# A four-layer GNN and mixer kernel: the place of one marker that says when bias rows are loaded

## The chip, the cores and the metric

The kernel runs on one core of a Trainium2 chip. The metric is the device time of one execution in microseconds. Each comparison is made between kernels run on the same chip.

## What is computed

The input is a table of 1250 nodes by 512 features and 20000 edges. Four layers follow one another, each a graph convolution, a mixer and a feed-forward or expert network, all added to a residual. The change touches the mixer of layer 0, which has two inner layers (`DEPTH` is 2). Each computes, on the whole table:

```
y = layernorm(x, ln1_g[i], ln1_b[i])
q, k, v = y @ Wq[i] + bq[i], y @ Wk[i] + bk[i], y @ Wv[i] + bv[i]
...                                   # linear attention over 8 heads gives o
x = x + o @ Wo[i] + bo[i]
y = layernorm(x, ln2_g[i], ln2_b[i])
h = gelu(y @ W1[i] + b1[i])           # 512 -> 2048
x = x + h @ W2[i] + b2[i]             # 2048 -> 512
```

Here `W1` is 512 by 2048 and `W2` 2048 by 512. The rows `bv`, `bo` and `b2` are vectors of 512 numbers that are added to every node.

## The kernel before

**Weights.** Every 512 by 512 weight block is a unit. The program uses 47 of them, in a fixed order, in two slots of SBUF (`UNIT_SLOTS`). In the first inner layer they are 1 `Wk`, 2 `Wv`, 3 `Wq`, 4 `Wo`, and then `W1` and `W2` cut into four blocks, b = 0 to 3: units 5 and 6, 7 and 8, 9 and 10, 11 and 12. The second inner layer has units 13 to 24 in the same order, so that block b = 1 is there units 19 and 20.

A unit arrives in four quarters of 256 KB. SP loads a quarter in f32 into one of two raw slots (`raw`, L2775), and GpSimd splits it into a high and a low f16 part with three instructions (L2588, L2590, L2592). A raw slot is free for the next load once its quarter is split. GpSimd starts on a unit when TensorE has finished with the unit two before, which held the same slot. TensorE waits for all four quarters of its unit ahead of each GEMM.

**Expert weights.** The same two raw slots and the same GpSimd instructions also prepare the expert weights of the later layers: after the quarters of units 6 to 11 and 18 to 25 come four expert quarters each (L2804; `SPLIT_AFTER`), after units 4, 5, 16 and 17 thirty-six. They are stored in DRAM (L2730).

**Rows.** The 18 bias rows and small tables pass through two SBUF slots (`row_slots`). SP loads row j when row j - 2 has been released by the engine that read it (`row_release`, a wait on a semaphore of VectorE). Where in SP's program that load stands is set by `row_pos`: the TensorE program calls `uses_row()`, which emits no instruction and notes how many units have been taken so far. SP's program is a loop over the units u; behind the quarters of unit u it places the load of row j when `row_pos[j - 2] + 1 <= u`, and then the expert quarters that belong to u. The queue is executed in order, and a wait holds up all that stands behind it.

**The four blocks.** For each b, TensorE computes `h` transposed (`gemm_T`, L492, or by chunks L460 for b = 0), 12 PSUM banks of 12 matmuls; ScalarE applies bias and Gelu and writes the high part (L1326, L1327), VectorE the low part (L1752). Then TensorE computes `h @ W2` (`gemm_N`, L506, 120 matmuls in 10 banks), which VectorE adds to the stream (L1805). In block b = 1, VectorE also adds the row `b2` of the inner layer to the ten tiles of the stream, one addition (`row_to`, L1772) behind each of the first ten low parts; the release of that row is the end of the tenth addition. Row 3 of the list is `b20` (first inner layer), row 5 is `bo1`; row 6 is `b21` and row 8 `L0sb2`. The names in the rows below: `ps` is a PSUM bank, `ARENA` the working memory, `AT` where split expert quarters are staged.

```
while rows_sent < len(ROWS) and row_pos[rows_sent - ROW_SLOTS] + 1 <= u:
    load_row(rows_sent)
    rows_sent += 1
```

Of the kernel before, what the change touches and what calls it, by code (L numbers as in the profile page):

```python
# [84 lines left out]
def build(nc, x_in, src_in, dst_in, units_in, moe_in, be1_in, cols_in, rows_in, eb_in, gb2_in, proj_in, out):  # L85
    ctx = ExitStack()
    with ctx:
# [5 lines left out]
        def sem(name):  # L93
            if name not in sems:
                sems[name] = ctx.enter_context(nc.semaphore(name))
            return sems[name]
# [41 lines left out]
        def nat(buf, t, a=0, b=D):  # L138
            return buf[0:R, t * D + a:t * D + b]
# [231 lines left out]
        def _(pe):  # L371
# [4 lines left out]
            def left(ring):  # L376

                log = given[ring]
                if len(log) < len(RING[ring]):
                    return sem("ident"), 1  # L380
                before, value = log[len(log) - len(RING[ring])]
                return sem(before), value

            def bank(ring, name):

                log = given[ring]
                promised[name] = promised.get(name, 0) + 1
                log.append((name, promised[name]))
                return PS[RING[ring][(len(log) - 1) % len(RING[ring])]]

            def loaded(is_raw=False):

                n = unit_is_raw.count(is_raw)
                return (sem(f"unit_raw{n % 2}"), 16 * (n // 2 + 1)) if is_raw else (sem("quarter_split"), KC * (n + 1))

            def unit(is_raw=False):

                u = len(unit_release)
                unit_release.append(None)
                unit_is_raw.append(is_raw)  # L400
                slot = units[:, u % UNIT_SLOTS, :]
                if is_raw:
                    return u, slot.rearrange("p (k n) -> p k n", k=KC)
                return u, slot.bitcast(F16).rearrange("p (g k n) -> p g k n", g=2, k=KC)

            def free(u, ring):
                unit_release[u] = (f"filled_{ring}", len(given[ring]))
# [23 lines left out]
            def transposed_chunk(src, src_name, name, c):  # L431

                t0, nt = CH[c]
                pe.wait_ge(sem(src_name), s.more(src_name, nt))
                for k in range(KC):
                    pe.wait_ge(*left("act"))
                    o = bank("act", name)
                    for j in range(nt):
                        ins = pe.transpose(o[:, j * R:(j + 1) * R], src(t0 + j, k * 128, (k + 1) * 128), ident[0:R, 0:R])  # L439
                    ins.then_inc(sem("filled_act"), 1)  # L440

            def by_chunks(operand, use, lows, waits=(KC, KC, KC)):

                for c in range(len(CH)):
                    operand(c)
                    if c:
                        pe.wait_ge(sem(lows), s.more(lows, waits[c - 1]))
                        use(c - 1)
                pe.wait_ge(sem(lows), s.more(lows, waits[-1]))
                use(len(CH) - 1)  # L450

            def gemm_T_chunk(w, b, name, c, n_oc=4):

                t0, nt = CH[c]
                steps = [(k, g, h) for k in range(KC) for g, h in PARTS]
                for oc in range(n_oc):
                    pe.wait_ge(*left("act"))
                    o = bank("act", name)
                    for i, (k, g, h) in enumerate(steps):
                        ins = pe.matmul(o[:, 0:nt * R], w[:, g, k, oc * 128:(oc + 1) * 128], th(b, h, k, t0, nt), start=(i == 0), stop=(i == len(steps) - 1))  # L460
                    ins.then_inc(sem("filled_act"), 1)
# [12 lines left out]
            def gemm_T(terms, name, n_oc=4, direct=False, by_chunk=False, between=None):  # L474


                order = [(oc, c) for c in CH for oc in range(n_oc)] if by_chunk else [(oc, c) for oc in range(n_oc) for c in CH]
                for i_bank, (oc, (t0, nt)) in enumerate(order):
                    if i_bank == 3 and between:
                        between()  # L480
                    for _, _, n in terms:
                        if oc == 0 and n and not (between and by_chunk and t0):
                            if direct:
                                pe.wait_ge(sem("lo_D"), s.more("lo_D", n))
                            else:
                                pe.wait_ge(sem("lo_T"), s.more("lo_T", n))
                    pe.wait_ge(*left("act"))
                    o = bank("act", name)
                    steps = [(w[:, g, k, oc * 128:(oc + 1) * 128], th(b, h, k, t0, nt))
                             for w, b, _ in terms for k in range(KC) for g, h in PARTS]  # L490
                    for i, (wt, mv_) in enumerate(steps):
                        ins = pe.matmul(o[:, 0:nt * R], wt, mv_, start=(i == 0), stop=(i == len(steps) - 1))  # L492
                    ins.then_inc(sem("filled_act"), 1)

            def gemm_N(srcT, w, name, ks=range(KC), by_chunk=False, between=None, waits=(KC, KC, KC)):

                steps = [(k, g, h) for k in ks for g, h in PARTS]
                for t in range(T):
                    if between:
                        between(t)  # L500
                    if by_chunk and t in CHUNK_STARTS:
                        pe.wait_ge(sem("lo_T"), s.more("lo_T", waits[CHUNK_STARTS.index(t)]))
                    pe.wait_ge(*left("dve"))
                    o = bank("dve", name)
                    for i, (k, g, h) in enumerate(steps):
                        ins = pe.matmul(o[0:R, :], th(srcT, h, k, t, 1), w(k, g), start=(i == 0), stop=(i == len(steps) - 1))  # L506
                    ins.then_inc(sem("filled_dve"), 1)

            def uses_row():
                row_pos.append(len(unit_release))  # L510
# [175 lines left out]
            for dep in range(2):  # L686
# [92 lines left out]
                for b in range(4):  # L779
                    pe.wait_ge(*loaded())  # L780
                    u, w = unit()
                    if b == 0:
                        by_chunks(lambda c: transposed_chunk(lambda t, a, b: nat(Y, t, a, b), "y", "yT", c),
                                  lambda c: gemm_T_chunk(w, "YT", "hT", c), "lo_T", (KC, KC, 2 * KC))
                    else:
                        gemm_T([(w, "YT", 0)], "hT", by_chunk=True)
                    free(u, "act")
                    pe.wait_ge(*loaded())
                    u, w = unit()
                    if b == 1:  # L790
                        uses_row()
                    gemm_N("Q", lambda k, g: w[:, g, k, :], "read_dve", by_chunk=True, waits=(0, KC, KC) if b == 0 else (KC, KC, KC))
                    free(u, "dve")

# [2110 lines left out]
```

## Time and profile before

| | |
|---|---|
| time, median of 3 runs | 3232.83 us (3224.84 to 3234.21) |
| profiled execution, its own time | 3232.83 us |
| its span | 3230.8 us |
| TensorE matmul busy | 2791.9 us, 86% |
| GpSimd busy | 1197.5 us, 37% |
| mean granted TensorE clock | 0.922 |

The span is what the profile covers; the execution's own time is 2.0 us more. Busy shares are means over all stages. The rows below are mostly of the timeline: each row is one instruction, or several alike merged, with its start from the start of the span, its length, its engine, its line and its operands; where the engine was idle before it, brackets give that time and what ended it. For SP's queue, a merged row of three issues runs from the start of the first to the end of the last.

### The profile page before, as it was taken

The numbers are of one execution on the slowest core, as the hardware profiler recorded it, in microseconds if no ns is written. First come the engines' busy times: TensorE is split into PE (matmuls) and PEld (weight loads), VectorE is DVE, ScalarE is ACT, GpSimd is POOL, SyncE is SP. The second block draws the span as 40 slices with busy tenths as digits, with TensorE's granted clock in tenths as the row PEclk, the third lists the DMA queues.
The fourth block names the chain that finished last, engine by engine and source line by source line (L and its number), as shares of the span: only waits on it lengthen the run. The fifth ranks groups of instructions, "written<-read, shape, count | busy, mean of one in ns | idle before, by whom it ended". The sixth has DMA issues, their size and how long they took to land. (4 is left out here: it accounts for less than half of the span.)

```text
span 3230.8 us, 45745 instructions
## 1 busy us (share of the span) xinstructions
PE 2791.9 (86%) x16779; PEld 1782.6 (55%) x16779; DVE 1695.1 (52%) x3399; ACT 1070.7 (33%) x2432; POOL 1197.5 (37%) x1445
## 2 busy tenths in 40 slices
PE   8997989899988989989996865999699968579874
PEld 4654567565556756555554544777446645345553
DVE  8865668543565854366625545222247356551544
ACT  3243326423332641321313322444232225320132
POOL 2030677676367757842402221111004216400042
PEclk9998989899998999989997986999899979888887
DMA  2001345433144533431100004999801039700198
GB/s 62 1 27 53 114 149 156 131 105 108 40 125 141 166 109 116 126 92 40 43 1 26 27 28 159 417 415 416 288 7 41 23 147 334 236 22 1 32 349 275
DMA packets 163938, 415.31 MB, mean 129 GB/s; under 512 B 23931, under 2 KB 75675, under 8 KB 140236
## 3 DMA queue, kind: packets, MB, share of 16 engines
q1 hardware_dynamic: 149213, 362.10, 33.1%
q0 software_dynamic: 12960, 42.48, 3.4%
q10 hardware_dynamic: 1555, 7.95, 1.0%
q8 instruction: 130, 2.13, 0.3%
q14 instruction: 80, 0.66, 0.1%
HBM read 325.37 MB, written 87.09 MB: 128 GB/s over the span
## 5 line engine op out<-in xcount | busy, mean ns | idle before, releaser
L2588 POOL TENSOR_SCALAR raw<-raw 128x512 f32<-128x512 f32 x380 | 272.6, 717 | 1144.3 <-PE ps L492 310.3
L506 PE MATMUL ps<-units,ARENA 128*125 128x512 f16 x2160 | 474.4, 381 | 1.6 <-DVE ARENA L1805 1.2
L1752 DVE TENSOR_TENSOR ARENA<-tmp,ARENA 128x500 f16<-128x500 f32 (+3 forms) x289 | 207.3, 721 | 382.7 <-ACT ARENA L1327 201.6
L492 PE MATMUL ps<-ARENA,units 128*128 128x500 f16 (+1 forms) x2160 | 390.4, 343 | 2.0 <-DVE ARENA L2477 2.0
L506 PEld LDWEIGHTS ps<-units,ARENA 128*125 128x125 f16 x2160 | 290.8, 137 | 180.5 <-DVE X L2299 16.5
L492 PEld LDWEIGHTS ps<-ARENA,units 128*128 128x128 f16 x2160 | 211.9, 98 | 180.3 <-issue 9.4
L1326 ACT ACTIVATE tmp<-ps,cols 128x500 f32<-128x500 f32 (+1 forms) x204 | 130.1, 638 | 380.8 <-PE ps L492 339.7
L2592 POOL TENSOR_TENSOR AT<-raw,AT 128x512 f16<-128x512 f32 x200 | 239.5, 1198 | 17.0
L2592 POOL TENSOR_TENSOR units<-raw,units 128x512 f16<-128x512 f32 x180 | 221.5, 1231 | 15.3
L2636 POOL DMA_INDIRECT ARENA<-rows_d,proj x81 | 80.5, 993 | 388.7 <-DVE ARENA L2107 362.7
L2641 POOL DMA_INDIRECT picks_d<-ARENA,proj x81 | 82.1, 1013 | 344.4 <-DVE ARENA L2147 344.4
L439 PE MATMUL ps<-ident,ARENA 125*128 125x125 f32 x400 | 76.7, 343 | 147.7 <-issue 65.1
L946 PE MATMUL ps<-ARENA 128*128 128x128 f16 x3240 | 192.5, 221 | 0.0
L946 PEld LDWEIGHTS ps<-ARENA 128*128 128x128 f16 x3240 | 188.2, 99 | 1.4 <-DVE ARENA L2138 0.5
L661 PE MATMUL ps<-proj,ARENA 128*125 128x512 f32 x320 | 172.9, 632 | 17.9 <-ACT ARENA L1507 10.7
L961 PE MATMUL ps<-ARENA 128*128 128x512 f16 x810 | 184.2, 380 | 0.0
L471 PE MATMUL ps<-units,ARENA 128*125 128x512 f16 x720 | 161.4, 386 | 0.0
L460 PE MATMUL ps<-ARENA,units 128*128 128x500 f16 (+1 forms) x792 | 150.0, 352 | 3.5 <-ACT ARENA L1327 3.5
L439 PEld LDWEIGHTS ps<-ident,ARENA 125*128 125x128 f32 x400 | 57.8, 177 | 166.9 <-issue 80.1
L1540 ACT ACTIVATE tmp<-ps,proj 128x128 f32<-128x128 f32 x270 | 108.1, 401 | 118.9 <-PE ps L946 81.8
L1805 DVE SCALAR_TENSOR_TENSOR ARENA<-ps,ARENA 125x512 f32<-125x512 f32 x100 | 69.0, 690 | 137.1 <-PE ps L506 112.6
L2590 POOL CAST AT<-raw 128x512 f16<-128x512 f32 x200 | 130.7, 654 | 12.8
(439 smaller groups left out, 4854.9 us busy)
## 6 DMA issues: line engine op xcount, KB each, us to landing
ARENA<-split_d SPq DMA_DIRECT2D x135, 1024.0 KB
raw<-in_moe SPq DMA_DIRECT2D x200, 256.0 KB, 3.1
split_d<-AT SPq DMA_DIRECT2D x200, 256.0 KB, 2.5
raw<-in_units SPq DMA_DIRECT2D x180, 256.0 KB, 2.5
ARENA<-split_d SPq DMA_DIRECT2D x27, 1280.0 KB
rows_d<-ARENA SPq DMA_DIRECT2D x6, 896.0 KB
ARENA<-picks_d SPq DMA_DIRECT2D x6, 896.0 KB
ARENA<-picks_d ACTq DMA_DIRECT2D x6, 896.0 KB
```

The source lines that it names most:

```text
L439: ins = pe.transpose(o[:, j * R:(j + 1) * R], src(t0 + j, k * 128, (k + 1) * 128), ident[0:R, 0:R])
L460: ins = pe.matmul(o[:, 0:nt * R], w[:, g, k, oc * 128:(oc + 1) * 128], th(b, h, k, t0, nt), start=(i == 0), stop=(i == len(steps) - 1))
L471: ins = pe.matmul(o[0:R, :], th(srcT, h, k, t, 1), w[:, g, k, :], start=(i == 0), stop=(i == len(steps) - 1))
L492: ins = pe.matmul(o[:, 0:nt * R], wt, mv_, start=(i == 0), stop=(i == len(steps) - 1))
L506: ins = pe.matmul(o[0:R, :], th(srcT, h, k, t, 1), w(k, g), start=(i == 0), stop=(i == len(steps) - 1))
L661: return pe.matmul(o[0:R, :], tr(buf, hp, t, 1), proj[:, dep, :], start=True, stop=True)
L946: ins = pe.matmul(o[:, oc * B:(oc + 1) * B], w1[:, gw, kk, oc * 128:(oc + 1) * 128], tile_T[g % 2][:, h, kk, :], start=(i == 0), stop=(i = ...
L961: ins = pe.matmul(o[:, :], tile_H[(g - 1) % 2][:, h, b * KC + kk, :], w2[:, gw, kk, :], start=False, stop=(b == halves - 1 and i == len(st ...
L1752: tt(lo, tmp[:, staged[0] % STAGES, 0:width], hi, ALU.subtract).then_inc(sem("lo_T"), s.one("lo_T"))
L2588: pool.tensor_scalar(r, r, WEIGHT_SCALE, 1.0, ALU.mult, ALU.mult).then_inc(sem("pool_step"), 1)
L2590: pool.tensor_copy(hi, r).then_inc(sem("pool_step"), 1)
L2592: pool.tensor_tensor(lo, r, hi, ALU.subtract).then_inc(sem(name), 1)
```

## The change

The call of `uses_row()` that stands for the row `b2` moves from the second GEMM of block b = 1 to the first GEMM of block b = 0.

```
@@ -780,6 +780,7 @@
                     pe.wait_ge(*loaded())
                     u, w = unit()
                     if b == 0:
+                        uses_row()
                         by_chunks(lambda c: transposed_chunk(lambda t, a, b: nat(Y, t, a, b), "y", "yT", c),
                                   lambda c: gemm_T_chunk(w, "YT", "hT", c), "lo_T", (KC, KC, 2 * KC))
                     else:
@@ -787,8 +788,6 @@
                     free(u, "act")
                     pe.wait_ge(*loaded())
                     u, w = unit()
-                    if b == 1:
-                        uses_row()
                     gemm_N("Q", lambda k, g: w[:, g, k, :], "read_dve", by_chunk=True, waits=(0, KC, KC) if b == 0 else (KC, KC, KC))
                     free(u, "dve")
```

The count noted becomes 6 instead of 9 in the first inner layer, and 18 instead of 21 in the second. On TensorE, VectorE, ScalarE and GpSimd the instructions and their order are the same. On SP two loads stand elsewhere. In SP's program before, the row load of the first inner layer (`bo1`, the only `row_slots` row) stands behind the quarters of unit 10:

```order
L2730 DMA split_d<-AT 256x1x512 [waits staged_split]
L2775 DMA raw<-in_units 128x512
L2775 DMA raw<-in_units 128x512 [waits quarter_split] x2
L2708 DMA row_slots<-in_rows 125x512 [waits dve_step]
L2804 DMA raw<-in_moe 128x512 [waits quarter_split] x2
L2730 DMA split_d<-AT 256x1x512 [waits staged_split]
L2804 DMA raw<-in_moe 128x512
```

In SP's program of the change it stands behind the quarters of unit 7, with the expert quarters that follow unit 7, and the first quarter of unit 8 (last row), behind it (lines are one lower there):

```order
L2774 DMA raw<-in_units 128x512
L2774 DMA raw<-in_units 128x512 [waits quarter_split] x2
L2707 DMA row_slots<-in_rows 125x512 [waits dve_step]
L2803 DMA raw<-in_moe 128x512 [waits quarter_split] x2
L2729 DMA split_d<-AT 256x1x512 [waits staged_split]
L2803 DMA raw<-in_moe 128x512
L2729 DMA split_d<-AT 256x1x512 [waits staged_split]
L2803 DMA raw<-in_moe 128x512
L2729 DMA split_d<-AT 256x1x512 [waits staged_split]
L2774 DMA raw<-in_units 128x512
```

The load moved up past three cycles of unit and expert quarters, and its wait for VectorE (`dve_step`) with it. The load of `L0sb2` moves in the same way in the second inner layer, from behind unit 22 to behind unit 19.

## Rows read from the trace of the kernel before

**Rows 1.** The page's engine totals: busy us, share of the span, instructions.
```profile
PE 2791.9 (86%) x16779; PEld 1782.6 (55%) x16779; DVE 1695.1 (52%) x3399; ACT 1070.7 (33%) x2432; POOL 1197.5 (37%) x1445
```

**Rows 2.** Timeline of TensorE, blocks 1 to 3: start us, us, engine, line, what.
```profile
678.59 25.55 PE L492 MATMUL ps<-ARENA,units 128*128 128x500 f16 x144
703.97 26.06 PE L506 MATMUL ps<-units,ARENA 128*125 128x512 f16 x120
...
781.15 25.55 PE L492 MATMUL ps<-ARENA,units 128*128 128x500 f16 x144
...
1264.15 26.06 PE L506 MATMUL ps<-units,ARENA 128*125 128x512 f16 x120
```

**Rows 3.** Busy us by engine in block 1's first GEMM, then clock, DMA share.
```profile
678.70:704.00 25.30, 25.30 (x146) 13.96 (x144) 19.12 (x19) 12.46 (x22) 22.71 (x23) 1.00 0.29 87
```

**Rows 4.** Timeline of GpSimd, splits of units 7, 8, 9 and experts between.
```profile
661.92 1.16 POOL L2592 TENSOR_TENSOR units<-raw,units 128x512 f16<-128x512 f32 x1
663.31 0.62 POOL L2588 TENSOR_SCALAR raw<-raw 128x512 f32<-128x512 f32 x1 [0.23 <-DMA raw<-in_moe]
...
673.72 1.16 POOL L2592 TENSOR_TENSOR AT<-raw,AT 128x512 f16<-128x512 f32 x1
...
690.05 1.16 POOL L2592 TENSOR_TENSOR units<-raw,units 128x512 f16<-128x512 f32 x1
...
695.86 1.16 POOL L2588 TENSOR_SCALAR raw<-raw 128x512 f32<-128x512 f32 x1 [1.09 <-DMA raw<-in_moe]
...
706.82 0.82 POOL L2588 TENSOR_SCALAR raw<-raw 128x512 f32<-128x512 f32 x1 [0.98 <-DMA raw<-in_units]
...
716.38 1.16 POOL L2592 TENSOR_TENSOR units<-raw,units 128x512 f16<-128x512 f32 x1
717.67 0.62 POOL L2588 TENSOR_SCALAR raw<-raw 128x512 f32<-128x512 f32 x1
...
741.05 1.16 POOL L2592 TENSOR_TENSOR units<-raw,units 128x512 f16<-128x512 f32 x1
```

**Rows 5.** Timeline of SP's queue: start us, us of issue, line, transfer.
```profile
637.87 20.51 SPq L2775 DMA_DIRECT2D raw<-in_units  x3
660.60 2.83 SPq L2804 DMA_DIRECT2D raw<-in_moe  x2
...
736.74 0.33 SPq L2708 DMA_DIRECT2D row_slots<-in_rows  x1
```

**Rows 6.** Timeline of VectorE, row additions (L1772) and low parts (L1752).
```profile
695.86 0.69 DVE L1772 TENSOR_TENSOR ARENA<-ARENA,row_slots 125x512 f32<-125x512 f32 x1
...
701.41 1.64 DVE L1772 TENSOR_TENSOR ARENA<-ARENA,row_slots 125x512 f32<-125x512 f32 x1
...
706.03 0.68 DVE L1772 TENSOR_TENSOR ARENA<-ARENA,row_slots 125x512 f32<-125x512 f32 x1
...
805.04 0.42 DVE L1752 TENSOR_TENSOR ARENA<-tmp,ARENA 128x250 f16<-128x250 f32 x1 [0.86 <-ACT ARENA L1327]
...
1031.10 11.46 DVE L1772 TENSOR_TENSOR ARENA<-ARENA,row_slots 125x512 f32<-125x512 f32 x10
...
1265.76 0.68 DVE L1772 TENSOR_TENSOR ARENA<-ARENA,row_slots 125x512 f32<-125x512 f32 x1
```

**Rows 7.** Timeline of TensorE around two pauses, with idle time in brackets.
```profile
571.59 1.45 PE L439 MATMUL ps<-ident,ARENA 125*128 125x125 f32 x12
...
576.75 10.53 PE L471 MATMUL ps<-units,ARENA 128*125 128x512 f16 x48
...
592.99 0.68 PE L439 MATMUL ps<-ident,ARENA 125*128 125x125 f32 x2 [5.08 <-DVE ARENA L1792]
593.46 18.11 PE L471 MATMUL ps<-units,ARENA 128*125 128x512 f16 x72
...
1940.17 2.73 PE L439 MATMUL ps<-ident,ARENA 125*128 125x125 f32 x12 [26.15 <-issue]
```

**Rows 8.** Busy us by engine after the first of these pauses, then clock.
```profile
593.40:597.40 4.00, 4.00 (x12) 2.23 (x11) 0.60 (x2) 0.38 (x1) 3.12 (x4) 0.50 0.48 132
```

More of the change, by code:

```diff
@@ L782, in _ @@
                     if b == 0:
+                        uses_row()
                         by_chunks(lambda c: transposed_chunk(lambda t, a, b: nat(Y, t, a, b), "y", "yT", c),
@@ L789, in _ @@
                     u, w = unit()
-                    if b == 1:
-                        uses_row()
                     gemm_N("Q", lambda k, g: w[:, g, k, :], "read_dve", by_chunk=True, waits=(0, KC, KC) if b == 0 else (KC, KC, KC))
```

## The prediction

> **What bounds the kernel now.** I read the page first: TensorE is busy 86% of the span, GpSimd 37%, and no other engine is above 52% [rows 1]. An average like that says nothing about the one stage that the change touches, so I went to TensorE in order of time through the four feed-forward blocks of the first mixer layer [rows 2]. There GEMM follows GEMM, each of 120 or 144 matmuls in 25.6 to 26.1 us, with no idle time printed before any of them, and the table of the stretch of the second block's first GEMM shows the granted clock at 1.00 and TensorE busy for all of it [rows 3]. So a microsecond by which a weight unit is late there is a microsecond of the kernel, and what has to be read is the chain that makes the units ready.
>
> That chain is SP loads a quarter into one of two raw slots, GpSimd splits it in three instructions, SP loads the next one. GpSimd finishes the split of unit 8 (the second half of block b = 1) at 690.05 + 1.16 = 691.2 and TensorE begins with it at 703.97 [rows 2, 4]: a lead of 12.8 us. The lead is half a GEMM, no more, because a unit's slot only comes free when TensorE is done with the unit two before.
>
> **The change part by part.** The added call records a position, and the only consumer of that position is SP's program. No instruction appears or goes, on any engine; on SP two row loads (bo1 in the first layer, L0sb2 in the second) move up by three units, from behind the raw loads of unit 10 (22) to behind those of unit 7 (19). Each keeps its wait: its slot must have been released by VectorE, and the release of the first is the end of the tenth addition of row b20, done inside block b = 1.
>
> In the kernel before, SP reached that load at 736.74 and issued it in 0.33 us [rows 5], while the tenth addition had ended at 706.03 + 0.68 = 706.7 [rows 6]: the wait cost nothing. Now SP reaches it when the last raw load of unit 7 is out, at 637.87 + 20.51 = 658.4 [rows 5], 48 us ahead of that release. SP executes in order, so behind the waiting load stand the four expert-weight quarters that follow unit 7 (the first went out at 660.60 before), then the four quarters of unit 8, which TensorE wants at 703.97. GpSimd splits in the same order and has nothing to work on. There is no deadlock in it: the additions need block b = 1's first GEMM, whose unit 7 is already loaded.
>
> Step 1, when the release comes. In the trace it is 706.7, on a VectorE slowed by GpSimd: the additions take up to 1.64 us in this stretch (701.41), yet 0.69 for the one that started at 695.86, as GpSimd came out of a wait of 1.09 us for a transfer; GpSimd's own instruction that started with it took 1.16 instead of 0.62 [rows 4, 6]. Now GpSimd is silent from 661.92 + 1.16 = 663.1 on. Without that drag the tenth low-part subtraction would start as in block b = 3, where GpSimd had finished: 805.04 for a GEMM that started at 781.15, an offset of 23.9 [rows 2, 6]. From 678.59 that is 702.5; plus 0.42 for it and 0.69 for the addition, 703.6. Bounds: 703.5 and 706.7. I take 703.6, since GpSimd's silence is certain. Here the Trainium skill has a rule, "SBUF — State Buffer", section "SBUF: two separate sides" (and "Who interferes with whom"): a VectorE instruction with two SBUF inputs and a GpSimd instruction that reads SBUF exclude each other, and the later one waits for the whole of the other. By that rule the addition (two inputs in SBUF) runs at its bare length as soon as GpSimd rests, and the release falls at 703.6; were the spread of lengths due to something else, it would be 706.7 and each layer 3.1 us dearer. The rows bear the rule out so far.
>
> Step 2, from the release to a ready unit 8. SP issues the row (0.33 us), then the first expert quarter; from issue to the start of its split took 660.60 to 663.31, 2.7 us [rows 5, 4]. With 0.1 us for the wake-up (my estimate, as no row shows it alone) the first split starts at 703.6 + 3.1 = 706.7. Four expert quarters took 663.31 to 674.9 (673.72 + 1.16), 11.6 us; then a gap of about 0.7 us (706.82 is 1.0 after the split before it); then four unit quarters, 706.82 to 717.5, 10.7 us [rows 4]. Together 23.0 us. The same eight quarters in the busiest stretch, 717.67 to 741.05 + 1.16, took 24.5 [rows 4]; without any gap the first sum would be 22.3. These are the bounds. So unit 8 is ready at 706.7 + 23.0 = 729.7, and TensorE, which was to start at 703.97, starts at about 729.8: 25.8 us late.
>
> Step 3, the clock. After a pause of 5.08 us ahead of 592.99 the granted clock was 0.50 from 593.4 to 597.4, and 72 matmuls of 512 columns took 18.11 us, where 48 of the same at full clock took 10.53, that is 15.8 for 72: 2.3 us lost [rows 7, 8]. After a pause of 26.15 us twelve transposes took 2.73 us, against 1.45 for the twelve at 571.59 [rows 7], the ratio of 1.2 to 2.4 GHz. The pause here is of that length, so I charge 2.3 us; bounds nothing and 2.5.
>
> Step 4, what is late next. With unit 8 ready, GpSimd goes on to four expert quarters and unit 9, 23 to 24.5 us, while the GEMM with unit 8 takes 26.1 + 2.3. Unit 9 arrives 4 us ahead, and each later cycle adds about 1 us to the lead until the slots limit it again. No second pause. The removal of the loads at their old places gives back 0.33 us of SP, off the path.
>
> The second layer repeats it: the tenth addition of b21 starts at 1265.76, the GEMM that unit 20 feeds at 1264.15 [rows 2, 6]: 1.6 us apart, where the first layer has 706.03 - 703.97 = 2.1. So I take the same pause twice. Nothing after the second layer runs by a clock of its own: the expert-weight staging keeps its place relative to TensorE, and the delay is carried to the end.
>
> Sum: (25.8 + 2.3) x 2 = 56.2 us. The profiled execution took 3232.83 us (span 3230.8 and 2.0 around it), which is also the median, so 3232.8 + 56.2 = 3289.0. Bounds per layer: low 703.5 + 3.1 + 22.3 + 0.1 - 703.97 = 25.0 without a clock loss; high 706.7 + 3.1 + 24.5 + 0.1 - 703.97 + 2.5 = 32.9. Twice that is 50.0 to 65.8.
>
> **The rivals.** (a) Not slower. The wait is already met when SP gets there, or the 12.8 us of lead swallow it; the row merely comes earlier. It decides at a release of about 703.97 - 26.1 = 677.8: earlier than that, and unit 8 is in time. The row bo1 is first read at 1031.10 [rows 6], 294 us after its load before, so even the earliest load gains nothing: 3232.8. The Trainium skill, "DMA: Bandwidth & Descriptors", section "Rules for kernel authors", advises to issue a DMA early and to wait for it late; taken alone it would put the change here, at 3232.8. Against it stands a release at 703.6, since even the first addition needs the GEMM that begins at 678.59. (b) Dearer: GpSimd does not win its lead back, and units 9 to 11 are late too. For it: under load a cycle took 24.5 us against a GEMM of 25.6, a margin of 1.1. Against it: the first cold GEMM lends 2.3. It would add some 2 us to each of two GEMMs a layer: 3289 + 8 = 3297. (c) Half: only one layer pays, or a later wait on something other than TensorE swallows one of the pauses. For it: TensorE has long waits in later stages (26.15 us ahead of 1940.17 [rows 7]), so not all of the span is bound by it. Against it: by the program, what it waits for there depends on the output of the mixer, so it moves with the last GEMM. 3232.8 + 28.1 = 3261.
>
> **How the numbers follow.** The forecast has 0.84, (b) 0.06, (c) 0.05, (a) 0.04, and 0.01 for a gain that I can name no mechanism for. The predicted time is the forecast's, 3289. The range: the fastest run before, 3224.84, plus 50.0 gives 3275; the slowest, 3234.21, plus 65.8 gives 3300, and 3305 with most of (b). About 0.3%, 10 us, is what a measurement can tell from no change. Slower by more: 0.84 + 0.06 + 0.05 = 0.95; within it 0.04; faster 0.01.
>
> **What would show it.** In the profile after: SP's row load at about 703.6 instead of 736.74, with the slot release by VectorE named as its releaser and a wait of some 45 us; GpSimd idle from 663 to 707 and waiting for a transfer of expert weights; the additions of b20 at 0.68 to 0.69 us each; a TensorE pause of 24 to 29 us ahead of the GEMM with unit 8, put down to GpSimd's split, and a granted clock of 0.50 at its start; no idle time ahead of the following GEMMs; the same in the second layer. The forecast fails if the release comes ahead of 678, if unit 8's split does not start after it, or if the pauses are there and the span is not longer by their sum.

## The result and the profile after

| | before | after |
|---|---|---|
| median of the runs | 3229.32 us (3224.84 to 3234.21, 4 runs) | 3281.01 us (3273.92 to 3289.95, 4 runs) |
| ratio, 95% interval | 1 | 1.0162 (1.0128 to 1.0196) |
| profiled execution, its span | 3230.8 us | 3293.6 us |
| TensorE matmul busy | 2791.9 us | 2804.8 us |
| GpSimd busy | 1197.5 us | 1182.0 us |
| mean granted clock | 0.922 | 0.910 |

The changed kernel is slower by 52 us (41 to 63). Each answer below is of its profiled execution. The first one shows TensorE in order of time, in both inner layers, from the first GEMM of block b = 1 on. The columns are start, length, engine, line, what, and in brackets the idle time before it and what ended it.

```profile
675.43 25.55 PE L492 MATMUL ps<-ARENA,units 128*128 128x500 f16 x144
728.95 27.55 PE L506 MATMUL ps<-units,ARENA 128*125 128x512 f16 x120 [27.97 <-POOL units L2591]
756.33 25.55 PE L492 MATMUL ps<-ARENA,units 128*128 128x500 f16 x144
781.71 26.06 PE L506 MATMUL ps<-units,ARENA 128*125 128x512 f16 x120
...
1266.28 25.55 PE L492 MATMUL ps<-ARENA,units 128*128 128x500 f16 x144
1320.10 28.91 PE L506 MATMUL ps<-units,ARENA 128*125 128x512 f16 x120 [28.27 <-POOL units L2591]
1348.85 25.55 PE L492 MATMUL ps<-ARENA,units 128*128 128x500 f16 x144
1374.23 26.06 PE L506 MATMUL ps<-units,ARENA 128*125 128x512 f16 x120
```

Against [rows 2], where the GEMM with unit 8 follows at once, there is a pause of 27.97 us ahead of it, ended by GpSimd's split, and one of 28.27 us in the second layer. The GEMMs behind it follow without a pause.

The cost can be read without the rest of the program, from the start of the GEMM with unit 7 (19) to the start of the one with unit 10 (22). In the kernel before, the rows that this needs beside those of [rows 2] are:

```profile
755.25 26.06 PE L506 MATMUL ps<-units,ARENA 128*125 128x512 f16 x120
...
1238.77 25.55 PE L492 MATMUL ps<-ARENA,units 128*128 128x500 f16 x144
...
1315.44 26.06 PE L506 MATMUL ps<-units,ARENA 128*125 128x512 f16 x120
```

In the first layer the distance is 781.71 - 675.43 = 106.28 us here and 755.25 - 678.59 = 76.66 before, which is 29.6 us more. In the second it is 1374.23 - 1266.28 = 107.95 here and 1315.44 - 1238.77 = 76.67 before, 31.3 us more. Together that is 60.9 us. I call this the local cost below.

SP's queue at the same place, to be held against [rows 5]:

```profile
633.95 21.26 SPq L2774 DMA_DIRECT2D raw<-in_units  x3
700.37 0.28 SPq L2707 DMA_DIRECT2D row_slots<-in_rows  x1
700.69 0.82 SPq L2803 DMA_DIRECT2D raw<-in_moe  x2
```

The last quarter of unit 7 went out at 655.2; then nothing until the row load at 700.37. The profile's list of waits (waiting line, its releaser, us in total, times, the longest) has SP's two waits, and names VectorE's row addition as the releaser:

```profile
SPq L2707 <- DVE ARENA L1771: 90.3, 2, 45.1
```

GpSimd, which splits what SP loads, against [rows 4]:

```profile
658.88 1.16 POOL L2591 TENSOR_TENSOR units<-raw,units 128x512 f16<-128x512 f32 x1
705.85 0.62 POOL L2587 TENSOR_SCALAR raw<-raw 128x512 f32<-128x512 f32 x1 [45.81 <-DMA raw<-in_moe]
...
708.35 0.62 POOL L2587 TENSOR_SCALAR raw<-raw 128x512 f32<-128x512 f32 x1
...
716.02 1.15 POOL L2591 TENSOR_TENSOR AT<-raw,AT 128x512 f16<-128x512 f32 x1
718.85 0.62 POOL L2587 TENSOR_SCALAR raw<-raw 128x512 f32<-128x512 f32 x1 [1.68 <-DMA raw<-in_units]
...
727.74 1.15 POOL L2591 TENSOR_TENSOR units<-raw,units 128x512 f16<-128x512 f32 x1
...
751.37 1.16 POOL L2591 TENSOR_TENSOR units<-raw,units 128x512 f16<-128x512 f32 x1
```

It was done with unit 7 at 660.0 and started the first expert quarter at 705.85, 45.81 us idle. Eight quarters later, at 727.74 + 1.15 = 728.9, unit 8 was ready, and TensorE started with it at 728.95. Unit 9 was ready at 752.5 and used at 756.33. Last, the additions of b20 on VectorE (the first and the tenth of the ten additions, and the low part ahead of the tenth), against [rows 6]:

```profile
680.10 0.68 DVE L1771 TENSOR_TENSOR ARENA<-ARENA,row_slots 125x512 f32<-125x512 f32 x1
...
699.31 0.42 DVE L1751 TENSOR_TENSOR ARENA<-tmp,ARENA 128x250 f16<-128x250 f32 x1
699.65 0.69 DVE L1771 TENSOR_TENSOR ARENA<-ARENA,row_slots 125x512 f32<-125x512 f32 x1
```

All ten take 0.68 or 0.69 us, where up to 1.64 was seen before, and the tenth ends at 700.34, which is 24.9 us after the start of its GEMM; before it was 28.1.

### The profile page after: what moved, and what is told of

Same layout as the page of the kernel before. It is cut to its first block and busy times, and to the rows that moved or that the text cites. A ratio compares the mean times of both kernels' runs of the same rounds, so it can differ in the third digit from the quotient of the medians.

```text
span 3293.6 us, 45745 instructions
## 1 busy us (share of the span) xinstructions
PE 2804.8 (85%) x16779; PEld 1790.3 (54%) x16779; DVE 1675.3 (51%) x3399; ACT 1067.9 (32%) x2432; POOL 1182.0 (36%) x1445
## 5 line engine op out<-in xcount | busy, mean ns | idle before, releaser
L2587 POOL TENSOR_SCALAR raw<-raw 128x512 f32<-128x512 f32 x380 | 261.9, 689 | 1219.9 <-PE ps L492 300.8
L506 PE MATMUL ps<-units,ARENA 128*125 128x512 f16 x2160 | 479.2, 384 | 56.8 <-POOL units L2591 56.2
L1751 DVE TENSOR_TENSOR ARENA<-tmp,ARENA 128x500 f16<-128x500 f32 (+3 forms) x289 | 198.4, 690 | 399.2 <-ACT ARENA L1326 215.9
L471 PE MATMUL ps<-units,ARENA 128*125 128x512 f16 x720 | 163.9, 390 | 0.0
L2589 POOL CAST AT<-raw 128x512 f16<-128x512 f32 x200 | 132.0, 660 | 12.8
```

The costliest lines, as they stand in the source:

```text
L471: ins = pe.matmul(o[0:R, :], th(srcT, h, k, t, 1), w[:, g, k, :], start=(i == 0), stop=(i == len(steps) - 1))
L1751: tt(lo, tmp[:, staged[0] % STAGES, 0:width], hi, ALU.subtract).then_inc(sem("lo_T"), s.one("lo_T"))
L2587: pool.tensor_scalar(r, r, WEIGHT_SCALE, 1.0, ALU.mult, ALU.mult).then_inc(sem("pool_step"), 1)
L2589: pool.tensor_copy(hi, r).then_inc(sem("pool_step"), 1)
```

## The experiments

Seven runs after the first of the change, one of them the change again. The local costs are read as above; the timed difference is the ratio's, with its interval, times the median of the runs of before taken beside it.

| kernel | local cost, layer 1, 2 | sum | timed difference |
|---|---|---|---|
| the change | 29.6, 31.3 | 60.9 us | +52 us (41 to 63) |
| the change again | 30.0, 31.4 | 61.4 | +71 (63 to 80) |
| first layer only | 30.2, 0.0 | 30.2 | +37 (27 to 47) |
| load behind unit 8 | 5.0, 5.5 | 10.5 | +8 (2 to 16) |
| release in block 0, early | 0.0, 0.0 | 0.0 | +7 (-1 to +15) |
| wait alone | 28.3, 28.1 | 56.4 | +52 (42 to 62) |
| release one GEMM earlier | 8.4, 8.4 | 16.9 | +12 (4 to 20) |
| experts ahead of the wait | 18.2, 18.7 | 36.9 | +38 (27 to 50) |

My theory was that the waiting row load holds up, on an in-order queue, the quarters behind it, and that the pause follows from the release time and the work that is left after it.

**The change again.** The changed kernel, its text unchanged.

> The changed kernel once more, five rounds, to pin the size. Theory (waiting row load holds up the expert quarters and unit 8 on SP's queue): each layer pauses TensorE for about 28 us and costs 1.5 to 2.9 us of clock behind it, as its profile showed (29.6 and 31.3 us), so +55 to +62 us, with the median nearer +58. Rival (part of the loss is given back in later stages, as the timed medians of +52 us against +62 us in the profiled pair could mean): +48 to +53 us, and the starts of the later stages would be shifted less than the sum of the two pauses.

The local costs are 30.0 and 31.4 us, the first run's within 0.4. The timed +71 us is above both my ranges, and the first measurement's +52 lies in the rival's, which I had made from it; 61 lies inside the first interval and 1.6 us below the second. A rival in which a part is given back has nothing for it in this second measurement. What the traces show of the spread stands at the end.

**First layer only.**

```
                     if b == 0:
-                        uses_row()
+                        if dep == 0:
+                            uses_row()
...
-                    gemm_N("Q", ...)
+                    if b == 1 and dep == 1:
+                        uses_row()
+                    gemm_N("Q", ...)
```

> Only the first inner layer's marker is moved; the second's stays in block b = 1. Theory: one pause of about 28 us ahead of the GEMM with unit 8, none ahead of the one with unit 20, and half of the loss: +27 to +31 us. Rival (the two pauses are not additive, or only one counts): either the full loss of +52 to +62 us or none of it.

```profile
723.16 27.59 PE L506 MATMUL ps<-units,ARENA 128*125 128x512 f16 x120 [28.47 <-POOL units L2594]
...
1272.39 26.06 PE L506 MATMUL ps<-units,ARENA 128*125 128x512 f16 x120
```

There is one pause of 28.47 us in the first layer and none in the second, ahead of the GEMM with unit 20 (1272.39). The local cost is 30.2 us, half of the change's 60.9: the two layers add up. The timed +37 is above my 27 to 31, which its interval of 27 to 47 holds.

**Load behind unit 8.** The marker goes to the second GEMM of block b = 0, so the load stands behind the quarters of unit 8.

```
                     if b == 0:
-                        uses_row()
                         by_chunks(...)
...
+                    if b == 0:
+                        uses_row()
                     gemm_N("Q", ...)
```

> The marker stands in block b = 0's second GEMM, so the load stands behind unit 8's quarters, ahead of the four expert quarters and unit 9. Theory: unit 8 is in time; SP reaches the load at about 688, waits until the release at about 704 to 707, and unit 9 is ready 28.5 us after it (what the changed kernel took from release to unit), about 733, where TensorE wants it at 729.9: a pause of 2 to 5 us a layer, +4 to +12 us with some clock loss. Rival (the loss comes from where the load is moved to, or from its transfer, and not from what stands behind it at the time of the release): +50 us or more, or exactly nothing.

TensorE of this kernel:

```profile
699.78 26.06 PE L506 MATMUL ps<-units,ARENA 128*125 128x512 f16 x120
728.94 27.24 PE L492 MATMUL ps<-ARENA,units 128*128 128x500 f16 x144 [3.10 <-POOL units L2592]
756.02 26.06 PE L506 MATMUL ps<-units,ARENA 128*125 128x512 f16 x120
...
1285.31 27.24 PE L492 MATMUL ps<-ARENA,units 128*128 128x500 f16 x144 [3.65 <-POOL units L2592]
```

Unit 8 is in time (no idle time ahead of 699.78), and the pause stands one GEMM later, ahead of unit 9, with 3.10 and 3.65 us. With the load one unit further down the queue the sum is a sixth of the change's, 10.5 us against 60.9: the release and the work behind it are the same, but that work now ends with unit 9, which is needed 26 us later than unit 8. It also shows that a pause of 3.10 us is enough to lose clock: the GEMM behind took 27.24 us where 25.55 is its length at full clock. The granted clock (third figure from the end) in its first two stretches of 2 us:

```profile
728.94:730.94 2.00, 2.00 (x8) 0.91 (x9) 0.00 (x0) 0.00 (x0) 1.74 (x3) 0.76 0.39 114
730.94:732.94 2.00, 2.00 (x7) 0.68 (x6) 0.00 (x0) 0.00 (x0) 1.78 (x3) 0.50 0.08 27
```

It is 0.76 in the first and 0.50 in the second. So here the clock had not fallen when TensorE went back to work; it fell while TensorE was already busy again.

**Release in block 0.** The load stays where the change puts it, and VectorE adds the row beside the low parts of block b = 0's `h`.

```
-                by_chunks(lambda c: low_parts("YT", "yT", c), lambda c: low_parts("Q", "hT", c))
+                def with_row(c):
+                    return lambda i: row_to(M, f"b2{dep}", KC * c + i) if KC * c + i < T else None
+
+                by_chunks(lambda c: low_parts("YT", "yT", c), lambda c: low_parts("Q", "hT", c, beside=with_row(c)))
                 for b in range(4):
-                    if b == 1:
-                        low_parts("Q", "hT", beside=lambda t: row_to(M, f"b2{dep}", t))
-                    elif b:
+                    if b:
```

> The load stands where the change puts it, behind unit 7, but VectorE adds the row b2 already beside the low parts of block b = 0, so that the slot is released at about 652, before SP gets there at 658. Theory (the wait does it): no pause ahead of the GEMM with unit 8; the time of the kernel before, 0 to +4 us for the additions in a stage where TensorE waits for the low parts. Rival (the transfer's early place, its DMA traffic or the order on SP does it): the pause stays, +50 us.

SP's queue of this kernel:

```profile
649.21 0.33 SPq L2708 DMA_DIRECT2D row_slots<-in_rows  x1
651.37 2.83 SPq L2804 DMA_DIRECT2D raw<-in_moe  x2
```

and its TensorE:

```profile
669.38 25.55 PE L492 MATMUL ps<-ARENA,units 128*128 128x500 f16 x144
694.77 26.06 PE L506 MATMUL ps<-units,ARENA 128*125 128x512 f16 x120
```

The row load goes out at 649.21, earlier than in the changed kernel by 51 us. The last addition had ended at 643.0, so there was no wait, and there is no pause: the local cost is 0.0, and the timed +7 us has an interval of -1 to +15. The early place costs nothing that can be told here; the wait does.

**Wait alone.** The kernel before, its loads at their old places, with the wait for the release put behind units 7 and 19.

```
                     load_row(rows_sent)
                     rows_sent += 1
+                if u in (7, 19):
+                    released = row_release[3 if u == 7 else 6]
+                    sp.wait_ge(sem(released[0]), released[1])
                 if u == 1:
```

> The kernel before, with the bo1 and L0sb2 loads at their old places behind units 10 and 22, and only the wait for VectorE's release placed behind units 7 and 19. Theory (the wait on an in-order queue does it, not the load): pauses as in the changed kernel, +50 to +65 us in all. Sub-question: in the changed kernel the first expert quarter began to be split 5.5 us after the release, where I had forecast 3.1. If the row's 256 KB in front of the two quarters make that difference, the distance falls to about 3 to 4 us here and each pause to 25.5 to 27; if it is the two quarters going out together, it stays at 5 or more. Rival (the early load does it): no pause, the time of before.

TensorE, SP's queue and GpSimd of this kernel, one fence each:

```profile
669.48 25.55 PE L492 MATMUL ps<-ARENA,units 128*128 128x500 f16 x144
720.75 28.48 PE L506 MATMUL ps<-units,ARENA 128*125 128x512 f16 x120 [25.72 <-POOL units L2592]
```

```profile
694.41 0.80 SPq L2807 DMA_DIRECT2D raw<-in_moe  x2
```

```profile
697.40 0.62 POOL L2588 TENSOR_SCALAR raw<-raw 128x512 f32<-128x512 f32 x1 [43.29 <-DMA raw<-in_moe]
```

The pause is back, with 25.72 us (25.41 in the second layer), so the wait makes it without the load. It also settles the sub-question. The release was at 694.38 (the tenth addition started at 693.70 and took 0.68), and the first expert quarter was split from 697.40: 3.0 us, where the changed kernel took 705.85 - 700.34 = 5.5. The quarters go out together in both. What differs is the row's load ahead of them (250 KB, 125 by 512 numbers of 4 bytes), and it costs 2.5 us a layer: 0.3 until SP issues the first quarter, the rest between that issue and its split.

**Release one GEMM earlier.** VectorE adds the row behind the ten results of block b = 0's second GEMM.

```
-                    if b == 1:
-                        low_parts("Q", "hT", beside=lambda t: row_to(M, f"b2{dep}", t))
-                    elif b:
+                    if b:
                         low_parts("Q", "hT")
...
-                    add_to(M, "read_dve", after=stream_done if b == 3 else None)
+                    add_to(M, "read_dve", after=stream_done if b == 3 else (lambda t: row_to(M, f"b2{dep}", t)) if b == 0 else None)
```

> The load stands where the change puts it, behind unit 7, but VectorE adds the row b2 in block b = 0, one addition behind each of the ten additions of the second GEMM's result, so the release comes one GEMM earlier, at about 680 in the time of the kernel before, and 22 us after SP gets there. Theory (unit 8 is ready 28.5 us after the release, whenever that is): ready at about 708.8 against 703.97, a pause of 4 to 6 us a layer, +8 to +16 us with clock losses of up to 2 us a pause. Rival (a wait of SP costs what it lasts, and 12.8 us of lead are all that is taken off): 22 - 12.8 = 9 us a layer. Rival (only a release within block b = 1 hurts): nothing.

TensorE, SP's queue and GpSimd:

```profile
677.60 25.55 PE L492 MATMUL ps<-ARENA,units 128*128 128x500 f16 x144
709.61 27.87 PE L506 MATMUL ps<-units,ARENA 128*125 128x512 f16 x120 [6.46 <-POOL units L2589]
```

```profile
679.24 0.28 SPq L2705 DMA_DIRECT2D row_slots<-in_rows  x1
```

```profile
684.78 0.62 POOL L2585 TENSOR_SCALAR raw<-raw 128x512 f32<-128x512 f32 x1 [21.74 <-DMA raw<-in_moe]
...
687.28 1.05 POOL L2585 TENSOR_SCALAR raw<-raw 128x512 f32<-128x512 f32 x1
...
708.40 1.15 POOL L2589 TENSOR_TENSOR units<-raw,units 128x512 f16<-128x512 f32 x1
```

The pause is 6.46 us (6.51), above my 4 to 6 and below the rival's 9. The release at 679.2 to the ready unit at 709.55 is 30.3 us, not 28.5: eight quarters took 24.8 us here, 23.0 in the changed kernel, since VectorE now works beside them (the instruction at 687.28 took 1.05 us, 0.62 at 708.35 in the changed kernel). The rival, a wait less the lead, is wrong for a reason that can be read too. In the kernel before, unit 8's split started so:

```profile
678.84 0.62 POOL L2588 TENSOR_SCALAR raw<-raw 128x512 f32<-128x512 f32 x1 [3.96 <-PE ps L506]
```

These 3.96 us of the old chain were GpSimd's own wait for TensorE to free the slot, and a late chain does not pay them. Counted from the GEMM with unit 7, the first expert quarter starts 22.5 us later than before; less 4.0, plus 0.9 for the slower split, less the lead of 12.8 is 6.6.

**Experts ahead of the wait.** The changed kernel, but at units 7 and 19 SP sends the four expert quarters before the row load. The added loop stands behind the code that sends those quarters.

```
-                while rows_sent < len(ROWS) and row_pos[rows_sent - ROW_SLOTS] + 1 <= u:
+                while u not in (7, 19) and rows_sent < len(ROWS) and row_pos[rows_sent - ROW_SLOTS] + 1 <= u:
...
+                while rows_sent < len(ROWS) and row_pos[rows_sent - ROW_SLOTS] + 1 <= u:
+                    load_row(rows_sent)
+                    rows_sent += 1
```

> As the changed kernel, but behind units 7 and 19 the four expert quarters come ahead of the waiting row load, so that only the unit quarters are held up. Theory (the pause is the work that stands behind the wait): GpSimd splits the experts in the shadow of the wait, and after the release only four unit quarters are left, 5.5 + 10.1 to 10.7 us after a release at about 703.5: unit 8 ready at about 719.5, a pause of 15 to 16 us a layer where the changed kernel has 28, and +32 to +38 us in all. Rival (the pause is set by when SP is released, not by what is queued): 28 us and +60 us as in the changed kernel.

TensorE and GpSimd:

```profile
671.73 25.55 PE L492 MATMUL ps<-ARENA,units 128*128 128x500 f16 x144
712.94 28.46 PE L506 MATMUL ps<-units,ARENA 128*125 128x512 f16 x120 [15.67 <-POOL units L2591]
```

```profile
702.84 0.62 POOL L2587 TENSOR_SCALAR raw<-raw 128x512 f32<-128x512 f32 x1 [34.74 <-DMA raw<-in_units]
...
711.74 1.15 POOL L2591 TENSOR_TENSOR units<-raw,units 128x512 f16<-128x512 f32 x1
```

The release came at 695.95 + 0.68 = 696.6, the first unit quarter started 6.2 us later, and the four took 10.1 us: a pause of 15.67 us (16.25 in the second layer, just above my 15 to 16). The release is as late as ever: 24.9 us after the start of the GEMM with unit 7, as in the changed kernel. So the pause follows from the release and the work that stands behind it, and 12.3 us of the 28.0 were the four expert quarters, which nobody needed then.

## Why the prediction held, point by point

**That it is slower, and by how much.** 3289 was forecast, in 3275 to 3305; the median is 3281.0. The forecast difference of 56.2 us lies in the interval of 41 to 63, but below the 63 to 80 of the change's second measurement, so that the timed numbers alone say little about its size. By the local cost, which is the sharper reading, it is 60.9: the mechanism was right, and one term was too small.

**Step 1, the release.** Forecast 25.0 us after the start of the GEMM (703.6 - 678.59), measured 24.9. The other end of the bound, 28.1, is what the kernel before took. The rule that I took from the Trainium skill, page "SBUF — State Buffer", section "Who interferes with whom", agrees with this trace: with GpSimd silent all ten additions ran in 0.68 or 0.69 us. That each engine waits for the whole of the other's instruction was not tried by itself.

**Step 2, from the release to unit 8.** This is the term that was mis-sized. I had 3.1 us to the first split, from a quarter that went out alone; it was 5.5, and the wait-alone kernel shows that the row's own transfer ahead of it makes 2.5 of it. The kernel with the release one GEMM earlier has the same 5.5 (679.2 to 684.78). I had counted SP's 0.33 us of issue for the row and not its 250 KB. From there, 23.0 us forecast and 23.04 measured (705.85 to 728.89). That it fits so closely is luck: the four expert quarters, the gap and the four unit quarters were 11.6, 0.7 and 10.7 in the forecast and 11.3, 1.7 and 10.0 here. The pause was forecast as 25.8 and is 28.0 and 28.3. Rival (a)'s condition shifts by the same term: with 28.5 us from release to unit, the release would have to come before 703.97 - 28.5 = 675.5 (an estimate) and not 677.8.

**Step 3, the clock.** Forecast 2.3 us a layer. The GEMM behind the pause took 27.55 us in the first layer and 28.91 in the second, against 26.06: 1.5 and 2.9 lost, 4.3 in all against my 4.6. Granted clock (the third figure from the end) in the first microseconds behind the two pauses:

```profile
728.95:730.95 2.00, 2.00 (x5) 1.20 (x6) 0.00 (x0) 0.00 (x0) 1.62 (x3) 0.50 0.42 128
730.95:732.95 2.00, 2.00 (x8) 1.15 (x7) 0.00 (x0) 0.00 (x0) 1.94 (x3) 0.77 0.01 3
1320.10:1322.10 2.00, 2.00 (x5) 1.21 (x6) 0.00 (x0) 0.00 (x0) 1.85 (x3) 0.50 0.48 117
1322.10:1324.10 2.00, 2.00 (x6) 1.02 (x5) 0.00 (x0) 0.00 (x0) 1.67 (x3) 0.50 0.15 56
```

Both start at 0.50, which is 1.2 of 2.4 GHz; the first pause's recovers within the second stretch, the other's not yet. The size differs from pause to pause, from 1.5 to 2.9 us in the same execution, and that my single figure came near their mean was luck.

**Step 4, what is late next.** Forecast a lead of about 4 us for unit 9 and no second pause. It is 756.33 - 752.53 = 3.8 us, and there is none, in either layer.

**The second layer.** Forecast equal; it is 0.3 us more of pause and 1.4 us more of clock.

**The rivals.** (a), the wait met already, is out: SP waited 45.1 us. Where the release does come early enough, in the kernel with the release in block 0, the early place costs nothing, as (a) had it. (b), units 9 to 11 late too, is out by step 4. (c), one layer only, is out by the first-layer kernel. As for a loss that is given back later, the local costs can't exclude it, but the timed differences can be held against them: over the eight rows of the table they lie between 9 us below and 10 above, and less than 1 above on average. Nothing regular is given back or added.

## What to carry to other kernels

On an in-order DMA queue, a load has to stand behind everything that is needed before its wait can end; if it stands ahead, that work is ready only at the release plus all that is queued behind the wait, and the pause is this less the time at which the busiest engine wants its next piece. How early a load may be placed is therefore read from two rows, when its slot is released and when the queue gets there. Where a wait can't be moved, put what nobody is waiting for ahead of it and not behind it, and count the waiting transfer's own bytes too.

## What was not expected of the hardware

The same instructions take a different time from execution to execution. Between the two feed-forward parts, from the end of the last GEMM of the first inner layer to the start of the second unit of block 0 in the second, the kernels have the same program. In the kernel before that stretch was 380.4 us:

```profile
832.44:1212.87 380.43, 342.71 (x1842) 224.27 (x1841) 242.79 (x492) 173.26 (x347) 244.22 (x288) 0.93 0.39 120
```

and in the first-layer-only kernel 368.0:

```profile
853.16:1221.11 367.95, 332.29 (x1842) 216.22 (x1841) 238.75 (x492) 172.81 (x347) 245.46 (x288) 0.96 0.40 124
```

The third figures from the end are the granted clock, 0.93 against 0.96, and TensorE's busy time is 342.71 against 332.29 us. That is 12 us in one stretch with nothing changed in it, about half of the 26 us between the fastest and the slowest of 21 runs of the kernel before taken together (3214.2 to 3240.2). The two profiled executions of the change differ by 22.1 us (3293.6 and 3271.5) and their local costs by 0.5 the other way, so that difference lies outside the stretches that the change touches. A spread of this kind can account for +52 and +71 us around the same local cost, but that it does is not shown, as the timed runs have no trace. Which pauses tip the clock in that stretch was not tried.

A transfer of 250 KB that SP issues in 0.28 us, ahead of two of 256 KB, delayed the split of the first of them by 2.5 us.

The clock that a pause costs does not follow the pause's length. Behind the 13 pauses of these kernels the GEMM was longer by 1.5 to 3.0 us: 1.7 behind the shortest, of 3.10 us, 2.4 behind one of 15.67, and 1.5 and 3.0 behind two of 28.
